# Softmax reciprocals and normalisation per chunk of four heads instead of per pair of chunks

**Profiler page.** How to read it: one execution, slowest core, us unless ns; L and a number is a source line. 1 busy time by engine, 2 the same in 40 slices (tenths; PEclk the granted TensorE clock), 3 DMA queues, 4 the chain that set the end, 5 groups by cost and what they waited for, 6 DMA issues and landing times.

```text
span 3694.1 us, 118896 instructions
## 1 busy us (share of the span) xinstructions
PE 3513.0 (95%) x39445; PEld 3225.7 (87%) x39445; DVE 2541.2 (69%) x6880; ACT 2717.3 (74%) x11281; POOL 2117.2 (57%) x2184
## 2 busy tenths in 40 slices
PE   7999999999999999999889999999999999999989
PEld 6999999989999999989878888888888888888889
DVE  5777777776666666669867776777667666766632
ACT  5777677777777777765467777777788888888877
POOL 3444444444444444433477777777777777777732
PEclk9999999999999999999999999999999999999999
DMA  6000000000000000000000000000000000000001
GB/s 139 0 0 0 0 0 0 0 17 2 0 0 0 0 0 0 0 23 0 17 2 0 0 0 0 0 0 0 1 2 0 0 0 0 0 0 0 1 13 34
DMA packets 33096, 23.16 MB, mean 6 GB/s; under 512 B 13087, under 2 KB 29535, under 8 KB 32991
## 3 DMA queue, kind: packets, MB, share of 16 engines
q1 hardware_dynamic: 32991, 21.81, 2.4%
HBM read 17.61 MB, written 4.19 MB: 6 GB/s over the span
## 4 chain that ended last, share of the span: by engine, by line
PE 62%; ACT 11%; POOL 10%; DVE 8%; issue 8%; DVEq 1%; ACTq 0%; POOLq 0%
PE bank L1026 10%; PE bank L1049 10%; PE bank L970 8%; PE bank L1016 7%; ACT probs L536 7%; PE bank L1003 7%; PE bank L972 6%; PE bank L971 6%; POOL kT L401 4%; PE bank L1039 4%; DVE rot_mul L807 3%; POOL probs L383 3%; POOL qT L401 2%; ACT v L526 2%; PE bank L1160 2%
## 5 line engine op out<-in xcount | busy, mean ns | idle before, releaser
L383 POOL TENSOR_TENSOR probs<-probs,inv_sum 128x1024 f32<-128x1024 f32 (+1 forms) x512 | 943.9, 1844 | 1033.9 <-DVE inv_sum L774 1033.9
L536 ACT ACTIVATE probs<-bank,neg_max 128x128 f32<-128x128 f32 (+1 forms) x4096 | 1490.6, 430 | 5.6 <-DVE neg_max L767 5.5
L536 ACT ACTIVATION_READ_ACCUMULATOR probs<-bank,neg_max 128x1 f32 x4096 | 1121.3, 274 | 0.0
L545 ACT ACTIVATE probsT<-bank 120x512 f32<-120x512 f32 (+1 forms) x640 | 357.9, 610 | 740.1 <-PE bank L1026 740.1
L807 DVE TENSOR_TENSOR rot_mul<-bank,turns 128x512 f32<-128x512 f32 (+1 forms) x1024 | 642.9, 669 | 338.3 <-POOL qT L401 261.8
L767 DVE TENSOR_REDUCE neg_max<-bank 128x4 f32<-128x512 f32 (+1 forms) x1024 | 649.5, 666 | 135.1 <-PE bank L1016 133.7
L1026 PE MATMUL bank<-ident,probs 128*128 128x128 f32 (+1 forms) x4096 | 544.0, 276 | 1.7 <-POOL probs L383 1.7
L1049 PE MATMUL bank<-w_o,oT 128*128 128x128 f32 x4096 | 508.5, 277 | 7.8 <-ACT oT L552 3.2
L1039 PE MATMUL bank<-probsT,v 128*64 128x128 f32 (+1 forms) x8192 | 503.7, 276 | 8.4 <-ACT probsT L545 4.3
L1049 PEld LDWEIGHTS bank<-w_o,oT 128*128 128x128 f32 x4096 | 477.1, 192 | 38.2 <-ACT oT L552 23.7
L1039 PEld LDWEIGHTS bank<-probsT,v 128*64 128x64 f32 (+1 forms) x8192 | 442.0, 137 | 43.4 <-ACT probsT L545 5.3
(11 more groups left out here) (109 smaller groups left out, 6984.7 us busy)
## 6 DMA issues: line engine op xcount, KB each, us to landing
out<-x_all SPq DMA_DIRECT2D x64, 64.0 KB, 1.6
ctx_all<-in_ctx SPq DMA_DIRECT2D x1, 2880.0 KB, 33.8
rot_mul<-in_L_xcond_q SPq DMA_DIRECT2D x2, 512.0 KB, 6.1
w_o<-in_L_xcond_o_w SPq DMA_DIRECT2D x2, 512.0 KB, 12.7
rot_mul<-in_L_xcond_sa_wkv SPq DMA_DIRECT2D x2, 512.0 KB, 4.6
w<-in_L_xcond_ff_w SPq DMA_DIRECT2D x3, 256.0 KB, 4.4
rot_mul<-in_L_xcond_ca_wkv SPq DMA_DIRECT2D x2, 384.0 KB, 4.2
x_all<-in_x SPq DMA_DIRECT2D x1, 512.0 KB, 4.2
```

The source lines that it names most:

```text
L383: pool.tensor_tensor(pg, pg, r, ALU.mult).then_inc(p_ready, 1)
L536: last = act.activation(probs[:, c_, k, 0:nk], bank[c_][:, k * nk:(k + 1) * nk], ACT.Exp, bias=neg_max[:, par, h:h + 1], accum_out=row_sum ...
```

**Timings so far.**

| | before |
|---|---|
| time, median of 3 runs | 3696.7 us (3696.5 to 3697.67) |
| profiled execution, its own time | 3695.94 us |
| its span | 3694.1 us |
| TensorE busy | 3513.0 us, 95% |
| ScalarE busy | 2717.3 us, 74% |
| VectorE busy | 2541.2 us, 69% |
| GpSimd busy | 2117.2 us, 57% |
| granted TensorE clock, mean | 0.995 |

**Computes.**

```python
def attn(q, k, v):                       # per sequence: 16 heads, 128 queries, 128 or 120 keys
    sim = einsum('hid,hjd->hij', q, k) * 64 ** -0.5
    a = softmax(sim, axis=-1)            # exp(sim - max) / sum
    out = einsum('hij,hjd->hid', a, v)
    return out @ wo + bo                 # + x
# block 1: x = attn(self) + x; x = attn(cross) + x; x = gated_mlp + x
# block 2: the same with rope(q), rope(k) and a plain MLP; layer norm with modulation before each
```

**Change tried.** The reciprocals are taken four times a step, for 128x4 sums each, in place of twice for 128x8, each after the exponentials of its own chunk. The normalisation runs four times over 128x512 (128x480) elements in place of twice over 128x1024 (128x960), and TensorE waits for each chunk by itself. In the lists of VectorE and GpSimd the new instructions stand in new places.

```diff
-            def normalize(st, b, par, p):
-                pool.wait_ge(inv_ready, b * 2 + (st["kfirst"] * 2 + p + 1))
-                pg = probs[:, 2 * p:2 * p + 2, :, 0:st["nk"]].rearrange("p c k j -> p (c k) j")
-                r = inv_sum[:, par, 2 * HC * p:2 * HC * (p + 1)].unsqueeze(2).to_broadcast([P, 2 * HC, st["nk"]])
+            def normalize(st, b, par, c_):
+                pool.wait_ge(inv_ready, b * CH + (st["kfirst"] * CH + c_ + 1))
+                pg = probs[:, c_, :, 0:st["nk"]]
+                r = inv_sum[:, par, HC * c_:HC * (c_ + 1)].unsqueeze(2).to_broadcast([P, HC, st["nk"]])
                 pool.tensor_tensor(pg, pg, r, ALU.mult).then_inc(p_ready, 1)
...
# GpSimd, plain_step
-                    normalize(st, b, par, 0)
-                    normalize(st, b, par, 1)
+                    for c_ in range(CH):
+                        normalize(st, b, par, c_)
...
# GpSimd, rotary_step
                     if pair:
                         rotated(pair[0], st, b + 2, *place, 0)
                     normalize(st, b, par, 0)
+                    normalize(st, b, par, 1)
                     if pair:
                         rotated(pair[0], st, b + 2, *place, 1)
                         rotated(pair[0], st, b + 2, *place, 2)
+                    normalize(st, b, par, 2)
+                    if pair:
                         rotated(pair[0], st, b + 2, *place, 3)
-                    normalize(st, b, par, 1)
+                    normalize(st, b, par, 3)
...
# VectorE
-            def inv_sums(st, b, par, p):
-                dve.wait_ge(exp_done, b * CH + (st["kfirst"] * CH + 2 * p + 2))
-                hs = slice(2 * HC * p, 2 * HC * (p + 1))
+            def inv_sums(st, b, par, c_):
+                dve.wait_ge(exp_done, b * CH + (st["kfirst"] * CH + c_ + 1))
+                hs = slice(HC * c_, HC * (c_ + 1))
                 dve.reciprocal(inv_sum[:, par, hs], row_sum[:, par, hs]).then_inc(inv_ready, 1)
...
# VectorE, plain_step
                     inv_sums(st, b, par, 0)
                     if pair:
                         copy_k(pair[0], st, b + 2, *place, 2, flex("Q2", par))
+                    inv_sums(st, b, par, 1)
                     if prev:
                         copy_o(*prev, par, 0)
+                    inv_sums(st, b, par, 2)
+                    if prev:
                         copy_o(*prev, par, 1)
                     if pair:
                         copy_k(pair[0], st, b + 2, *place, 3, flex("Q3", par))
-                    inv_sums(st, b, par, 1)
+                    inv_sums(st, b, par, 3)
...
# VectorE, rotary_step
                         rotate(pair[0], st, b + 2, 1, flex("Q1", par))
+                    inv_sums(st, b, par, 0)
                     if ahead:
                         layer_norm(*ahead, 1 - par)
-                    inv_sums(st, b, par, 0)
+                    inv_sums(st, b, par, 1)
                     if pair:
                         rotate(pair[0], st, b + 2, 2, flex("Q2", par))
+                    inv_sums(st, b, par, 2)
+                    if pair:
                         rotate(pair[0], st, b + 2, 3, flex("Q3", par))
-                    inv_sums(st, b, par, 1)
+                    inv_sums(st, b, par, 3)
...
# TensorE, turn_probs
-                if c_ % 2 == 0:
-                    pe.wait_ge(p_ready, b * 2 + (kfirst * 2 + c_ // 2 + 1))
+                pe.wait_ge(p_ready, b * CH + (kfirst * CH + c_ + 1))
```

**Effect.** New time over old: 1.0150, so slower.

| | before | after |
|---|---|---|
| time, median | 3696.97 us (4 runs, 3696.5 to 3697.67) | 3752.37 us (4 runs, 3751.98 to 3753.48) |
| ratio after to before | | 1.0150, 95% interval 1.0133 to 1.0168 |
| span of the profiled execution | 3694.1 us | 3750.4 us |
| TensorE busy | 3513.0 us | 3525.7 us |
| GpSimd busy | 2117.2 us | 2193.2 us |

A forecast was written before the change was run, and what follows sets the result against it. TensorE was taken to bound the kernel at 95% busy; 62 last key additions, each 0.7 us later, made 43 us, and with a little for two more waits in each step 3741 us, range 3722 to 3762 us.

The forecast's parts named there:

- What bounds the kernel, and that finer chunks release nothing: Whole kernel: TensorE, 95% busy, bounds it; it waits only 1.7 us in all for normalised chunks, so finer ones release nothing.
- The last key addition comes 0.7 us later in each pair: Second step of rotary pairs: third normalisation, 1.0 us, precedes the addition on GpSimd; TensorE starts scores 0.7 us later, 62 times.
- the forecast's side figures: Total time for other half-size normalisation lengths: 1.2 us would make it about 3760 us, 0.95 us about 3732 us.
- The first step of a pair is bound by TensorE and has slack on GpSimd, so it does not grow: First step of rotary pairs: TensorE bounds it and GpSimd has slack; no growth entered the sum for it.
- The more numerous waits: Each step: two more waits on VectorE and TensorE, put at a little on top of 43 us.
- The strongest way to the other side: Second rotary steps: first normalisation fits GpSimd's 1.46 us idle time, saving up to 0.3 us a pair, 3678 us; faster 0.07.

**Why the prediction was right, and which step of it missed.**

The main cause: the change puts the normalisation of the third chunk, 1.0 us of GpSimd, ahead of the last key addition of the rotary stages, for which TensorE waits at the end of every pair of sequences. (A pair takes two steps; the wait ends the second.) With that one operation moved back behind the addition the changed kernel took 1.0005 of the time before (0.9996 to 1.0015) in place of 1.0150. The forecast was 3741 us with 3722 to 3762; 3752.4 us was measured. So time and main mechanism were right, but 18 us of the growth came in steps that the forecast had put at no growth, and about 5 us of the forecast growth did not come: the two misses partly cancel, and that is luck.

*What bounds the kernel, and that finer chunks release nothing.* Right. TensorE waited 1.7 us in all for normalised probabilities, so there was next to nothing to gain in the plain stages, and they did not change: the first rotary scores start at 1857.3 us before and 1857.4 after.

*The last key addition comes 0.7 us later in each pair.* Right, part by part, in a second step of the self-attention stage. A half-size normalisation was put at 1.0 us and takes 1.01 us on average. The first one was to start 0.25 us sooner and starts 0.26 sooner (7.78 us after the scores, against 8.04). The addition was to end 0.7 us later and ends 0.69 later (14.53 against 13.84). The second steps grew by 0.65 and 0.64 us in the median; over both stages they hold 38.6 us more (18.0 and 19.9, and 0.7 for the step between the stages), where the sum said 62 x 0.7 = 43. One of the forecast's side figures doesn't follow from this chain: with 1.2 us for a half-size normalisation three of them stand ahead of the last addition, 0.6 us more in each of 62 pairs, which makes about 3778 us and not 3760. The measured 1.01 us left that without weight.

*The first step of a pair is bound by TensorE and has slack on GpSimd, so it does not grow.* This step failed, for the cross-attention stage. GpSimd did have slack, but VectorE did not: the first reciprocal now stands ahead of the layer norm and lets GpSimd start while VectorE still has to normalise the context, and that instruction then takes 0.99 us in place of 0.32. The rotation behind it comes late, TensorE waits for the bank that it empties, and the first steps go from 12.48 to 12.95 us, 14.4 us in the stage. With that instruction left out of the stage's loop they were back at 12.50 us and the kernel at 1.0088 of the time before, and the second steps of the stage were 0.26 us shorter as well; with the reciprocal back behind the layer norm the first steps were at 12.50 us too. Two first steps of the self-attention stage also ran part of their time at the lower of the clock's two levels, 1.2 GHz in place of 2.4, and lasted 14.17 and 14.18 us in place of 12.58, 3.2 of the 3.9 us that first steps grew by there. These 18 us are not in the sum; as the second steps came out 5 us under it, the time ended 11 us above the forecast. The more numerous waits, for which the forecast put "a little", don't explain them: with the third normalisation and the first reciprocal back in their places and all the finer grain kept, the kernel took 1.0001 of the time before (0.9992 to 1.0011).

*The strongest way to the other side.* The forecast put it at 3678 us and gave a faster kernel 0.07: the first normalisation runs wholly in the idle time of GpSimd. It did not, for GpSimd still idled 1.18 us ahead of it in place of 1.46. A part of the gain exists. With the third normalisation behind the last key addition, the early reciprocal shortens the second steps by 0.24 us in self-attention and 0.20 in cross-attention (13.86 and 13.82 against 14.10 and 14.02 with the reciprocal moved back too). But it gives as much back in the first steps of cross-attention (12.96 against 12.50), so that the whole moves from 1.0001 to 1.0005, within the intervals.

Read as a budget in the rotary steps of four profiles (before, after, after with the third normalisation moved back, and after with the first reciprocal moved back as well), the third normalisation's place is worth 49.4 us, the early reciprocal 1.3 us (13.5 less in second steps, 14.8 more in first ones), and 6.2 us remain between the last of them and the kernel before. The times don't show that remainder as a cost of the finer grain: on the chip of the last two the kernel before took 3702.7 us and the one with both moved back 3703.0, while the profile of the kernel before is of an execution of 3695.9 us.

**What to carry to other kernels.**

Splitting an operation gives places to put the halves, and the place decides: find the one operation on that engine for which the bounding engine waits, and keep every half that nobody waits for behind it. Before calling a step slack, look at it on every engine that feeds it, and at which instructions of VectorE will now start while GpSimd is at work. A wait of TensorE that grows may be followed by a loss of clock as well, so a sum of waits can come out too low.

**What the runs showed of the hardware.**

Two kinds of instructions of VectorE that read and write SBUF alone stood still while GpSimd worked on SBUF. The normalisation of the context, `cn`, 120x96, took 0.32 us in all 64 steps before; in the changed kernel all 64 start inside a normalisation of GpSimd, take 0.99 to 1.05 us and end 0.07 us behind it. The 128x2 addition of the layer norm's statistics takes 0.16 us in the median of both kernels. In the changed kernel it starts inside the last key addition in 125 rotary steps and ends 0.02 us behind it each time, as here, where the key addition ends at 2540.56:

```profile
2539.93 0.64 DVE L704 TENSOR_TENSOR mean_var<-mean_var_new,zero_eps 128x2 f32 x1
```

The reciprocals (0.17 us) and the rotations that read PSUM (1.18 to 1.29 us for two) ran at the same speed beside GpSimd. Not every overlap shows a stall: in the MLP stage of the first block 57 layer-norm instructions of 128x128 (`xn`) start 0.1 to 0.2 us before a GpSimd addition ends and take 0.34 us, as elsewhere. The page "SBUF — State Buffer" of the Trainium skill, section "Who interferes with whom", says that the two engines share one port pair, that "Whoever issues first gets the shared pair for the whole instruction" and that the other blocks fully; `cn` and the statistics' addition agree with it, and a head start of 0.07 us of GpSimd was enough. The same section counts `tensor_scalar`, which `cn` is, among the instructions that may take the pair, and has an instruction of VectorE with two inputs in SBUF, which the statistics' addition is, contend with one of GpSimd that reads SBUF.

TensorE's granted clock fell after some waits of about 2 us. With the first reciprocal moved back behind the layer norm, where TensorE waits 2.2 us ahead of most first steps of the self-attention stage, one such step showed a granted clock of 0.88 and another 1.00, and 17 of 32 lasted 13.8 to 14.2 us in place of 12.6. In the changed kernel, with waits of 2.00 us in the median, two of 32 lasted as long (after waits of 1.85 and 1.99 us). The second of them is the first of these windows (bounds, length, then busy us of PE, PEld, DVE, ACT and POOL), of which the third number from the end is the granted clock:

```profile
2239.60:2253.70 14.10, 14.04 (x159) 12.87 (x159) 8.10 (x17) 9.77 (x42) 8.23 (x10) 0.88 0.00 0
2268.40:2281.00 12.60, 12.53 (x163) 11.34 (x163) 8.10 (x17) 9.83 (x42) 8.32 (x10) 1.00 0.00 0
```

In the kernel before, with waits of 1.34 us in the median, no first step of that stage was over 13 us. The length of the wait alone doesn't decide it: in the kernel with the first reciprocal moved back, waits of 2.19 us in the cross-attention stage were followed by no such step, and in the one without the context's normalisation a wait of 1.72 us there was followed by one of 13.94 us. What else does stays open.
